# A DLRM tower on one core: closed-up products, smaller packing transfers, and an earlier dense part of the last layer 1

**Trace summary.** One profiled execution on the slowest core, in us unless ns is written; L12 is line 12 of the kernel. 1 busy time (PEld: TensorE's weight loads), 2 busy tenths in 40 slices (PEclk: granted clock), 3 DMA queues, 4 the chain that ended last, 5 costly groups with the idle time before them and its releaser, 6 DMA issues.

```text
span 410.6 us, 8012 instructions
## 1 busy us (share of the span) xinstructions
PE 379.5 (92%) x2976; PEld 352.5 (86%) x2976; DVE 244.9 (60%) x713; ACT 236.3 (58%) x429; POOL 281.0 (68%) x294
## 2 busy tenths in 40 slices
PE   5998989759895999999999999999999999999877
PEld 3788879658894999989999999989998999898766
DVE  6786997538583667637683667647682668113311
ACT  3467745625455665665657655665566664676334
POOL 5777777777777777777777777777777777771000
PEclk9999999989999999999999999999999999999989
DMA  7971141213222223222322222222322222221000
GB/s 210 262 240 46 46 105 52 71 46 87 62 56 69 70 55 82 73 53 65 83 67 65 66 67 70 73 70 54 85 64 59 65 71 73 66 59 46 6 14 2
DMA packets 21637, 30.54 MB, mean 74 GB/s; under 512 B 6960, under 2 KB 15864, under 8 KB 21472
## 3 DMA queue, kind: packets, MB, share of 16 engines
q0 software_dynamic: 9216, 18.89, 17.8%
q1 hardware_dynamic: 12041, 10.91, 10.2%
q10 hardware_dynamic: 343, 0.24, 0.2%
HBM read 26.86 MB, written 0.01 MB: 65 GB/s over the span
## 4 chain that ended last, share of the span: by engine, by line
PE 52%; POOL 33%; issue 10%; DMA 2%; ACT 1%; ACTq 1%; DVE 0%; POOLq 0%
POOL rows L263 33%; PE ps_gram L336 16%; PE ps_mlp L345 13%; PE ps_feat L315 8%; PE ps_feat L317 7%; PE ps_feat L279 4%; PE ps_feat L289 2%; PE ps_mlp L411 1%; DMA rows<-in_tbl,ids_now 1%; PE ps_mlp L352 1%; ACTq L202 1%; DMA ids_now<-in_ids_gathered 1%; PE ps_feat L352 1%; ACT hid L602 0%; POOLq L100 0%
## 5 line engine op out<-in xcount | busy, mean ns | idle before, releaser
L263 POOL DMA_INDIRECT rows<-in_tbl,ids_now x288 | 280.3, 973 | 89.3 <-issue 86.2
L761 DVE TENSOR_SCALAR hot<-ids_all,row_no 125x256 fp32r<-125x256 f32 x512 | 158.8, 382 | 6.6 <-PE ps_feat L312 3.2
L336 PE MATMUL ps_gram<-feat 128*123 128x108 f32 x1024 | 123.0, 274 | 3.4 <-ACT feat L524 3.4
L336 PEld LDWEIGHTS ps_gram<-feat 128*123 128x123 f32 x1024 | 115.9, 189 | 9.2 <-ACT feat L524 5.3
L315 PE MATMUL ps_feat<-hot,table_hi 125*128 125x256 f32 x480 | 117.5, 286 | 1.8 <-ACT stage L540 0.9
L317 PE MATMUL ps_feat<-hot,table_lo 125*128 125x256 f32 x480 | 115.2, 281 | 0.0
L510 DVE COPY z<-ps_gram 27x208 f32<-27x208 f32 x128 | 46.9, 367 | 102.6 <-PE ps_gram L336 95.1
L315 PEld LDWEIGHTS ps_feat<-hot,table_hi 125*128 125x128 f32 x480 | 90.4, 188 | 4.4 <-ACT feat L524 1.5
L317 PEld LDWEIGHTS ps_feat<-hot,table_lo 125*128 125x128 f32 x480 | 90.4, 188 | 0.0
L524 ACT COPY feat<-ps_feat 128x512 f32<-128x512 f32 (+1 forms) x80 | 76.3, 983 | 11.5 <-PE ps_feat L279 11.1
L510 ACT COPY z<-ps_gram 27x208 f32<-27x208 f32 x128 | 41.6, 325 | 52.9 <-PE ps_gram L336 49.3
(11 more groups left out here) (57 smaller groups left out, 319.8 us busy)
## 6 DMA issues: line engine op xcount, KB each, us to landing
rows<-in_tbl,ids_now POOLq DMA_INDIRECT x288, 2.5
table_lo_before<-in_tbl SPq DMA_DIRECT2D x8, 448.0 KB
dense<-in_dense_t SPq DMA_DIRECT2D x8, 128.0 KB
w_lo_before<-in_w SPq DMA_DIRECT2D x1, 1024.0 KB, 16.9
zp_lo_before<-in_dense_t SPq DMA_DIRECT2D x8, 128.0 KB, 2.4
zp_lo_before<-z SPq DMA_DIRECT2D x15, 39.0 KB
zp_lo_before<-z SPq DMA_DIRECT2D x15, 36.0 KB
w_lo_before<-in_w SPq DMA_DIRECT2D x1, 512.0 KB, 18.3
```

The source lines that it names most:

```text
L263: nc.gpsimd.indirect_dma_start(rows[:, row_at(t, f), :], None, gathered[f], bass.IndirectOffsetOnAxis(ap=ids_now[:, t, f:f + 1], axis=0),) ...
L336: mm = nc.tensor.matmul(ps_gram[at % 2][0:FOUR, c, 0:4 * F], four[:, 0:FOUR], four.rearrange("d (j f) -> d j f", f=FPAD)[:, :, 0:F], start ...
L761: op = nc.vector.tensor_scalar(hot[0:VROWS, u % HOTS, c, :], ids[0:VROWS, k, :], row_no[0:VROWS, no + UNIT * i + c:no + UNIT * i + c + 1], ...
```

**Timings so far.**

| what | before |
|---|---|
| time, median of 3 (us) | 413.27 (413.16 to 413.28) |
| profiled execution, its own time (us) | 412.45 |
| span of the profile (us) | 410.6 |
| TensorE busy (us, share of the span) | 379.5 (92%) |
| GpSimd busy | 281.0 (68%) |
| VectorE busy | 244.9 (60%) |
| ScalarE busy | 236.3 (58%) |
| products, TensorE busy (1024 matmul records for 512 matmuls) | 123.0 |
| mean granted TensorE clock | 0.992 |

**Computes.**

```python
e = jnp.stack([tbl_f[ids[:, f]] for f in range(26)], axis=1)      # 2048 x 26 x 128
combined = jnp.concatenate([e, r_dense_x[:, None, :]], axis=1)    # 2048 x 27 x 128
interact = jnp.einsum('bfd,bgd->bfg', combined, combined)
z = interact[:, triu_i, triu_j]                                   # i < j: 351 numbers
h = jnp.concatenate([z, r_dense_x], axis=1)                       # 479
h = jnp.maximum(h @ W_top1 + b_top1, 0.0)                         # 512
h = jnp.maximum(h @ W_top2 + b_top2, 0.0)                         # 256
y = h @ W_top3                                                    # 1
```

**Modification.**

- `feat` has 27 columns for a sample instead of 32, without zeros between. A product matmul takes 107 stationary columns (the last feature of the fourth sample is left out) and 104 moving ones (feature 0 of each sample is left out).
- A batch of products is copied out by one engine with four copies, even batches by VectorE and odd ones by ScalarE; before, both engines shared each batch with two copies each. The last batch is shared by halves.
- `z` holds the four groups of samples on other partitions, and a tile is packed by 36 transfers, each with one run of 96 elements on a partition at both ends; before, nine transfers with three runs of 128 elements each. For the last tile, 17 are issued on SyncE, 13 on ScalarE, 6 on GpSimd; before, 6 on SyncE and 3 on ScalarE.
- The matmuls that spread the ids over the partitions take 128 rows, of which 124 are zeros, instead of 4.
- In the last half, the dense part of layer 1 (12 matmuls) is made before layer 2 of the half before instead of after its layer 3, into other PSUM banks. ScalarE issues its transfers after the eviction of the last layer 1 result instead of ahead of it.
- `y` lies in `hid2`; the zeroing of the pad columns is gone.

```diff
-FPAD = 32
-FOUR = 3 * FPAD + F
+FOUR = 4 * F
+LOWER = F - 1
 BATCH = 8
 BATCHES = 4
+GROUPED = P // 4
+FROM_ROW = (0, 0, 0, 64)
+PLACE = (0, 1, 2, 0)
+PLACES = 3
...
 RECTS = [(3, 5), (6, 8), (9, 11), (12, 14), (15, 18), (18, 20), (21, 24), (24, 26), (1, 2)]
 RECT_AT = [sum(x[1] for x in RECTS[:n]) for n in range(len(RECTS))]
-LAST_BY_SP = 6
 ZP_CHUNKS = 4
-PACK = 16 * len(RECTS)
+PACK = 16 * 4 * len(RECTS)
+PACKS = [(i, j) for i in range(len(RECTS)) for j in range(4)]
+LAST_BY_SP, LAST_BY_ACT, LAST_BY_POOL = PACKS[:17], PACKS[17:30], PACKS[30:]
...
-        ident, ident_r = sb("ident", [P, P]), sb("ident_r", [PAIRS, PAIRS], F32R)
+        ident, ident_r = sb("ident", [P, P]), sb("ident_r", [P, PAIRS], F32R)
...
-        ids_few = sb("ids_few", [PAIRS, 2, HALF], I32)
-        ids_few_no = sb("ids_few_no", [PAIRS, 2, HALF], F32R)
+        at = (nc.sbuf_base + 31) // 32 * 32
+        ids_few_no = ctx.enter_context(nc.sbuf_tensor("ids_few_no", [P, 2, HALF], F32R, align_bytes=32))
+        ids_few = nc.alloc_sbuf_tensor_at("ids_few", [PAIRS, 2, HALF], I32, offset=at)
...
-        feat = [sb(f"feat{i}", [P, P * FPAD]) for i in range(FEATS)]
+        feat = [sb(f"feat{i}", [P, P * F]) for i in range(FEATS)]
         stage = sb("stage", [P, KEPT, P])
-        z = sb("z", [P, TABLES, P])
-        zp_hi = sb("zp_hi", [P, ZP_CHUNKS, HALF], F32R)
-        zp_lo, zp = zip(*[lo(f"zp_lo{i}", [P, ZP_CHUNKS, HALF]) for i in range(2)])
+        z = sb("z", [P, 2 * PLACES, TABLES, GROUPED])
+        zp_hi = sb("zp_hi", [P, 8, ZP_CHUNKS, GROUPED], F32R)
+        zp_lo, zp = zip(*[lo(f"zp_lo{i}", [P, 8, ZP_CHUNKS, GROUPED]) for i in range(2)])
...
+        y = hid2[0:1, 0, :]
...
-            return ps_feat[n - 2] if n in (2, 3) else ps_mlp[at % 2]
+            return ps_feat[n] if n in (0, 1) else last_gram[:, n - 2, :] if n in (2, 3) else ps_mlp[at % 2]
...
-        def pack_rects(eng, t, rects):
-            h, q = t // 2, 32 * (t % 4)
-            eng.wait_ge(z_by_act, BATCHES * (t + 1))
-            eng.wait_ge(z_by_dve, BATCHES * (t + 1))
-            for i in rects:
+        def pack_rects(eng, t, rects, done=None):
+            h = t // 2
+            eng.wait_ge(z_by_dve, BATCHES // 2 * (t + 1) + (t == TILES - 1))
+            eng.wait_ge(z_by_act, BATCHES // 2 * (t + 1))
+            for i, j in rects:
                 (g, height), at = RECTS[i], RECT_AT[i]
-                eng.dma_start(zp[h % 2][at:at + height, 0:WIDTH, P * (t % 2):P * (t % 2 + 1)],
-                              z[q:q + height, g - 1:g - 1 + WIDTH, :]).then_inc(packed[t % 4], 16)
+                eng.dma_start(zp[h % 2][at:at + height, 4 * (t % 2) + j, 0:WIDTH, :],
+                              z[F * j:F * j + height, PLACES * (t % 2) + PLACE[j], g - 1:g - 1 + WIDTH, :]
+                              ).then_inc(done or packed[t % 2], 16)
...
-                    sp.wait_ge(ids_few_ready, h)
+                    sp.wait_ge(ids_spread, PAIRS * h)
+                else:
+                    sp.wait_ge(constants_set, 2)
...
-                    sp.dma_start(zp[h % 2][:, ZP_CHUNKS - 1, :], dense_t[:, h * HALF:(h + 1) * HALF]
-                                 ).then_inc(packed_dense[h % 2], 16)
-                pack_rects(sp, t, range(len(RECTS)) if t < TILES - 1 else range(LAST_BY_SP))
+                    sp.dma_start(zp[h % 2][:, :, ZP_CHUNKS - 1, :], dense_t[:, h * HALF:(h + 1) * HALF].rearrange(
+                        "d (j c) -> d j c", c=GROUPED)).then_inc(packed_dense[h % 2], 16)
+                pack_rects(sp, t, PACKS if t < TILES - 1 else LAST_BY_SP)
...
+            pack_rects(pool, TILES - 1, LAST_BY_POOL, packed_by_pool)
...
-                nc.tensor.matmul(ps_feat[at % 2][:], ident_r[:, p:p + 1].broadcast_to([PAIRS, P]),
+                nc.tensor.matmul(ps_feat[at % 2][:], ident_r[:, p:p + 1].broadcast_to([P, P]),
...
                 at = BATCHES * t + b
                 if at >= 2:
-                    pe.wait_ge(z_by_act, at - 1)
-                    pe.wait_ge(z_by_dve, at - 1)
+                    pe.wait_ge([z_by_dve, z_by_act][at % 2], at // 2)
                 for c in range(BATCH):
-                    four = x[:, P * (BATCH * b + c):P * (BATCH * b + c + 1)]
-                    mm = nc.tensor.matmul(ps_gram[at % 2][0:FOUR, c, 0:4 * F], four[:, 0:FOUR],
-                                          four.rearrange("d (j f) -> d j f", f=FPAD)[:, :, 0:F], start=True, stop=True)
+                    four = x[:, FOUR * (BATCH * b + c):FOUR * (BATCH * b + c + 1)]
+                    mm = nc.tensor.matmul(ps_gram[at % 2][0:FOUR - 1, c, 0:4 * LOWER], four[:, 0:FOUR - 1],
+                                          four.rearrange("d (j f) -> d j f", f=F)[:, :, 1:F], start=True, stop=True)
                 mm.then_inc(gram_done, 1)
...
+            def last_layer1_dense():
+                h = HALVES - 1
+                pe.wait_ge(zp_lo_ready, h + 1)
+                pe.wait_ge(emptied, len(FEAT_AT))
+                for n in range(HID1 // P):
+                    if n == 2:
+                        pe.wait_ge(z_by_dve, BATCHES // 2 * TILES)
+                    three(OUTS * h + n, w1_hi, w1_lo, zp_hi, zp_lo[h % 2], n, ZP_CHUNKS - 1, True, False)
             def last_layer1():
                 h = HALVES - 1
-                at = OUTS * h
-                for n in range(HID1 // P):
-                    if n < 2:
-                        pe.wait_ge(mlp_copied, at + n - 1)
-                    elif n == 2:
-                        pe.wait_ge(emptied, len(FEAT_AT))
-                    if n == 0:
-                        pe.wait_ge(zp_lo_ready, h + 1)
-                    three(at + n, w1_hi, w1_lo, zp_hi, zp_lo[h % 2], n, ZP_CHUNKS - 1, True, False)
                 pe.wait_ge(zp_lo_ready, h + 3)
                 for n in range(HID1 // P):
                     for c in range(ZP_CHUNKS - 1):
-                        mm = three(at + n, w1_hi, w1_lo, zp_hi, zp_lo[h % 2], n, c, False, c == ZP_CHUNKS - 2)
+                        mm = three(OUTS * h + n, w1_hi, w1_lo, zp_hi, zp_lo[h % 2], n, c, False, c == ZP_CHUNKS - 2)
                     mm.then_inc(mlp_done, 1)
...
+            last_layer1_dense()
             layer2(h, 0)
             layer2(h, 1)
             layer3(h)
...
-        def copy_products(eng, copy, js, done, t, b):
+        def copy_products(eng, copy, done, t, b, groups=range(BATCH)):
             at = BATCHES * t + b
             eng.wait_ge(gram_done, at + 1)
-            if t >= 4 and b == 0:
-                eng.wait_ge(packed[t % 4], PACK * (t // 4))
-            q = 32 * (t % 4)
-            for j in js:
-                op = copy(z[q:q + F, :, 32 * j + BATCH * b:32 * j + BATCH * (b + 1)],
-                          ps_gram[at % 2][32 * j:32 * j + F, :, F * j + 1:F * (j + 1)].rearrange("p c g -> p g c"))
+            if t >= 2 and b < 2:
+                eng.wait_ge(packed[t % 2], PACK * (t // 2))
+            first, stop = groups[0], groups[-1] + 1
+            for j in range(4):
+                rows_of = slice(FROM_ROW[j], F * j + LOWER)
+                op = copy(z[rows_of, PLACES * (t % 2) + PLACE[j], :, BATCH * b + first:BATCH * b + stop],
+                          ps_gram[at % 2][rows_of, first:stop, LOWER * j:LOWER * (j + 1)].rearrange("p c g -> p g c"))
             op.then_inc(done, 1)
...
-            for b in range(BATCHES):
-                take(TILES - 1, b)
-            pack_rects(act, TILES - 1, range(LAST_BY_SP, len(RECTS)))
+            take(TILES - 1, 1)
+            take(TILES - 1, 3, range(BATCH // 2))
+            act.wait_ge(packed_dense[(h + 1) % 2], 16 * ((h + 1) // 2 + 1))
+            act.wait_ge(mlp_done, OUTS * h + HID1 // P)
+            split_zp(h + 1, slice(ZP_CHUNKS - 1, ZP_CHUNKS))
             result1(h, 3)
+            pack_rects(act, TILES - 1, LAST_BY_ACT)
             result2(h, 0)
+            zp_packed(TILES - 2)
+            split_zp(h + 1, slice(0, ZP_CHUNKS - 1), slice(0, 4))
             result2(h, 1)
-            act.wait_ge(packed_dense[(h + 1) % 2], 16 * ((h + 1) // 2 + 1))
-            split_zp(h + 1, slice(ZP_CHUNKS - 1, ZP_CHUNKS))
-            zp_packed(TILES - 2)
-            split_zp(h + 1, slice(0, ZP_CHUNKS - 1), slice(0, P))
+            zp_packed(TILES - 1)
+            split_zp(h + 1, slice(0, ZP_CHUNKS - 1), slice(4, 8))
             store_y(h)
-            zp_packed(TILES - 1)
-            split_zp(h + 1, slice(0, ZP_CHUNKS - 1), slice(P, HALF))
             for n in range(HID1 // P):
...
-                take(t - 1, 1)
                 build(h, 3)
                 take(t - 1, 2)
-                take(t - 1, 3)
...
-            for i in range(FEATS):
-                nc.vector.memset(feat[i][:].rearrange("d (s f) -> d s f", f=FPAD)[:, :, F:FPAD], 0.0
-                                 ).then_inc(pads_ready, 1)
+            nc.vector.memset(ids_few_no[:].bitcast(F32), 0.0).then_inc(constants_set, 1)
...
+            take(TILES - 1, 0)
+            take(TILES - 1, 2)
```

(91 more changed lines are left out.)

**After the run.** Change in run time: +21.7%.

The changed kernel takes 502.58 us (median of 8 runs, 501.28 to 503.65), the kernel before 413.01 us on the same chips. The ratio is 1.217, with a 95% interval of 1.215 to 1.219: slower by a little under 90 us. The profiled execution took 501.83 us, with a span of 500.0 us and a mean granted clock of TensorE of 0.887 (0.992 before).

The account below looks back on a forecast made before the run. It took GpSimd's gathers to bound the kernel until the last tile, then TensorE; 0.6 us from matmul spacing plus 2 us in the tail, less 0.5 for the clock, stated as about 2.2 us, gave 411.1 us (408.5 to 413.7).

Parts of the forecast that it names:

- a flat transfer costs 0.33 us to issue: Last tile's packing: 17 transfers on SyncE and 13 on ScalarE would take about 6 and 5 us to issue.
- a small flat transfer costs nearly as much to issue as today's 0.86 us: Strongest way to slower, in the tail: 17 issues take 14 us, packs land 16 us after the products, about 416 us.
- That the gathers bound the kernel before, and that TensorE's savings would be lost in waits for rows: Until the last tile: 288 gathers at 1.25 us make 360 us, so TensorE's earlier savings bring nothing.
- The spacing of the product matmuls, 94 ns in proportion to the stationary columns: Product matmuls: spacing falls from 107.6 to 94 ns, as 107/123 stationary columns; nothing gained if the spacing is a floor.
- The 0.6 us put down for it: Gain from closer product matmuls, only 96 of them behind the last wait for rows: at most 1.3 us, 0.6 taken.
- Layer 2 about 4 us after the products, and without the slowing: Tail: with the dense part in the gap and eviction before transfers, layer 2 starts some 4 us after the products, unslowed.
- The last part of layer 1 about 11 us after the products: Tail: after packing issue, landing and split, it starts about 11 us after the products against 13 before, gaining 2 us.
- A lowered clock at the end: Tail: after the new wait, a lowered clock may take back 0.5 us of the 2 us gained.

**Why the prediction was wrong.**

The prediction said 411.1 us, 408.5 to 413.7, with 0.69 for faster; 502.58 us were measured.

- **The main cause: SyncE became the bound engine, by the number of transfers that it issues.** 36 transfers a tile at 0.745 us each are about 27 us, while the gathers of a tile take 22.5 us. So the copies of the products wait for the packing to free their place (VectorE 125.6 us in all), TensorE for the copies (58.1 us) and GpSimd for TensorE (26.4 us), and the kernel takes 502.58 us. With 18 transfers a tile, each writing one group's products into two places, and so the same bytes in the same runs, the changed kernel took 412.24 us; with each of its nine packing transfers cut into four, the same bytes in shorter runs, the kernel before took 544.61 us.
- **The step that failed, its price: "a flat transfer costs 0.33 us to issue".** That price was read from one row, the load of `dense` from HBM with 128 rows of 1 KB. The flat packing transfers on SyncE, which read SBUF, cost 0.717 us in the median, between 0.568 and 1.362 us. The better row stood in the same profile: the nine packing transfers of before cost 0.69 to 0.89 us each on SyncE although they range from 2 to 26 partitions, so the cost was nearly one of count, not of size.
- **The step that failed, its place: issuing was counted in the tail alone.** Up to the last tile the prediction kept the gathers as the bound and put the issuing of 36 transfers a tile at nothing. It named "a small flat transfer costs nearly as much to issue as today's 0.86 us" as the way to slower, and priced it at 416 us, for the last tile only. It never multiplied by 36 and set the product against the 22.5 us of a tile. At 0.33 us that product is 12 us and harmless, at 0.745 us (with the gap between two issues) it is 27 us and rules the kernel. Even for the tail 416 us was too little: with the full count in the last two tiles alone the kernel took 431.25 us, because SyncE is then busy with tile 14 when tile 15 is ready.
- **That the gathers bound the kernel before, and that TensorE's savings would be lost in waits for rows: right.** With 18 transfers a tile TensorE was busy 366.6 us instead of 379.5, and the time was 412.24 us against 413.08; the last wait for rows stood at 358.95 us instead of 357.67. That the bound would stay there with 36 transfers a tile was the mistake.
- **The spacing of the product matmuls, 94 ns in proportion to the stationary columns: right.** In the trace after, the median from one record of a product to the next is 94.0 ns, where it was 107.5 ns; the chain of waits shows a batch of 16 records in 1.50 us. The moving columns fell too, from 108 to 104, and no run changed one of the two alone. The 0.6 us put down for it did not show: with 18 transfers a tile, 27.3 us passed from the last rows' arrival to the last product, where it was 26.5 us before.

```profile
216.06 1.50 PE ps_gram L350 x16
```

  The Trainium skill, page "TensorE: Matmul & The Clock Gate", section "LDWEIGHTS (loading the stationary operand)", gives a weight load as columns/1.2 ns: as an estimate 102.5 ns for 123 columns and 89.2 ns for 107. The measured spacings lie about 5 ns above each, and their difference, 13.5 ns, agrees with the estimated 13.3 ns.
- **Layer 2 about 4 us after the products, and without the slowing: right.** It started 4.0 us after the last product, with matmuls 0.12 us apart; before, it took 4.9 us and began at 0.21 us apart.
- **The last part of layer 1 about 11 us after the products: wrong, it was 27 us** (459.75 to 486.90), for the same reason: SyncE ended its issuing only at 484.6 us. The 13 transfers on ScalarE took 10.16 us instead of 5, but were through at 472.4. With 18 transfers a tile it was 11.2 us (13.0 before).
- **A lowered clock at the end: named, but sized too small (0.5 us).** In the 12.9 us ahead of it TensorE was busy for 1.9 us; the last part of layer 1 started with a granted clock of 0.50 (the level of 1.2 GHz; 1.00 before), and its first 18 matmuls took 4.21 us instead of 2.41. The whole part took 9.2 us instead of 7.1. With 18 transfers a tile it took 8.6 us, so that the lower clock took back 1.5 of the 1.8 us that the earlier start gave.

```profile
486.90:491.10 4.20, 4.20 (x19) 4.20 (x20) 0.42 (x1) 0.88 (x2) 0.00 (x0) 0.50 0.00 0
```

(In the fence: a stretch of the trace after, its length, the busy time and count of PE, PEld, DVE, ACT and POOL, the granted clock, the DMA share and GB/s.)

- **The sums.** The forecast's terms, 0.6 + 2 - 0.5, make 2.1 us where it says 2.2, and 17 times 0.86 us is 14.6 where it says 14; neither bears on the outcome. Even with 18 transfers a tile the median was only 0.8 us below that of the kernel before.

The Trainium skill, page "DMA: Bandwidth & Descriptors", section "Issuing engines are not separate DMA queues", says of several issuing engines that they only save the sequencer's time to initiate a DMA, "which is usually small relative to the DMA itself". In this kernel it isn't small: 0.717 us of issue stands beside 1.80 us from the start of SyncE's last packing transfer to its landing, and one issuing engine with 36 of them a tile set the time.

**What to carry to other kernels.**

Count the transfers that one engine issues in a period of the pipeline, multiply by the issue time of the same kind of transfer in the trace, and set it against the period before anything else; the busy table doesn't show this engine. Take the price from the transfers that are to be multiplied, not from another that only looks as simple. In this kernel a transfer that was cut into four flat ones kept nearly its whole issue time for each of them, 0.717 us instead of 0.792.

**What the runs showed of the hardware that was not expected.**

- On SyncE the issue time of the packing transfers, which read SBUF, hardly depends on what they move: 0.717 us in the median for one run of 384 bytes on a partition, 0.792 us for three runs of 512 bytes (before), 0.786 us for one run written to two places, with 2 to 26 partitions in each case. In the changed kernel it was 0.588 us with 2 partitions and 0.743 us with 26. The table loads from HBM, with 112 and 13 rows of 4 KB, cost 0.400 us in the median. Whether it is the source in SBUF that makes the difference was not tried: another load from HBM, that of the ids, cost 0.704 us in the median.
- GpSimd's six packing transfers took it 0.511 us in the median, less than those of the same size on SyncE: 0.510 us with 2 partitions (SyncE 0.588), 0.551 us with 26 (SyncE 0.743, ScalarE 0.791).
